# GpSimd's subtraction for the fifth pair-sum tile, moved from unit 1 to unit 0 of each block pair

**Profile.** The page is one execution under the profiler, slowest core; times in us unless marked ns, Lnnn a source line. Parts: engine busy times, 40 slices in busy tenths (PEclk is TensorE's granted clock), DMA queues, the critical chain, the costliest instruction groups (busy, mean ns, idle before and its releaser), DMA issues.

```text
span 1215.4 us, 17030 instructions
## 1 busy us (share of the span) xinstructions
PE 1190.5 (98%) x6517; PEld 486.9 (40%) x6517; DVE 1153.9 (95%) x557; ACT 648.9 (53%) x882; POOL 709.1 (58%) x721
## 2 busy tenths in 40 slices
PE   5999999999999999999999999999999999999998
PEld 5433443454434333333333333333333333333365
DVE  5789899998999999999999999999999999999994
ACT  3744354565554666556565555556655555665431
POOL 7757677858767574756657485665747562220202
PEclk7999999999999999999999999999999999999999
DMA  7699999999788787888878788887887987777730
GB/s 166 177 253 238 248 223 239 237 231 227 225 233 221 230 230 230 227 221 238 236 219 228 224 231 232 235 230 217 232 230 228 215 241 229 227 222 214 216 105 1
DMA packets 71226, 264.50 MB, mean 218 GB/s; under 512 B 28869, under 2 KB 37727, under 8 KB 40618
## 3 DMA queue, kind: packets, MB, share of 16 engines
q1 hardware_dynamic: 52632, 255.12, 75.4%
q0 software_dynamic: 15872, 4.09, 3.3%
q10 hardware_dynamic: 2642, 4.20, 1.5%
HBM read 259.14 MB, written 4.20 MB: 217 GB/s over the span
## 4 chain that ended last, share of the span: by engine, by line
PE 71%; POOL 14%; issue 8%; DVE 4%; ACT 1%; DMA 1%; POOLq 0%; ACTq 0%; DVEq 0%
PE accs L1020 53%; POOL emb L408 10%; PE l0w L973 7%; DVE prod L868 4%; PE l0w L933 3%; PE xe L1051 2%; PE xe L1029 2%; DMA emb<-in_tbl,idx 1%; PE l0w L916 1%; PE l0w L967 1%; POOL x3f L467 1%; POOL sq_last L427 1%; POOL zin L447 1%; PE accs L1016 0%; POOL zin L452 0%
## 5 line engine op out<-in xcount | busy, mean ns | idle before, releaser
L1020 PE MATMUL accs<-prod,w2s 128*64 128x512 f32 x2016 | 930.6, 594 | 0.7 <-DVE prod L868 0.5
L1020 PE MATMUL accs<-prod,w1s 128*64 128x512 f32 x2016 | 927.9, 593 | 0.0
L868 DVE TENSOR_TENSOR prod<-kept,xe 128x2048 f32<-128x2048 f32 x256 | 583.7, 2280 | 25.4 <-PE accs L1020 10.6
L868 DVE TENSOR_TENSOR prod<-kept,xp 128x2048 f32<-128x2048 f32 x256 | 582.9, 2278 | 7.2 <-ACT xp L628 7.2
L408 POOL DMA_INDIRECT emb<-in_tbl,idx x496 | 473.4, 954 | 173.8 <-issue 118.1
L1020 PEld LDWEIGHTS accs<-prod,w1s 128*64 128x64 f32 x2016 | 272.4, 137 | 430.3 <-issue 389.1
L1020 PEld LDWEIGHTS accs<-prod,w2s 128*64 128x64 f32 x2016 | 269.5, 137 | 40.7 <-issue 17.9
L603 ACT ACTIVATE sq<-l0w 128x1024 f32<-128x1024 f32 (+1 forms) x128 | 129.5, 1012 | 173.6 <-PE l0w L933 135.7
L973 PE MATMUL l0w<-sq,u 128*64 128x512 f32 x532 | 156.3, 593 | 4.2 <-ACT sq L603 3.8
L467 POOL TENSOR_TENSOR x3f<-x3f 64x512 f32<-64x512 f32 x31 | 39.5, 1276 | 177.9 <-ACT x3f L668 177.8
L651 ACT ACTIVATE xe<-accs 64x512 f32<-64x512 f32 (+1 forms) x130 | 73.1, 562 | 106.9 <-DVE prod L868 105.7
(11 more groups left out here) (122 smaller groups left out, 627.8 us busy)
## 6 DMA issues: line engine op xcount, KB each, us to landing
kept<-x_rows SPq DMA_DIRECT2D x252, 512.0 KB, 4.4
kept<-x_rows SPq DMA_DIRECT2D x450, 256.0 KB, 5.3
emb<-in_tbl,idx POOLq DMA_INDIRECT x496
x_rows<-x3f ACTq DMA_DIRECT2D x31, 128.0 KB
kept<-in_small SPq DMA_DIRECT2D x1, 562.5 KB
kept<-in_small SPq DMA_DIRECT2D x1, 546.9 KB
prod<-in_w_all SPq DMA_DIRECT2D x1, 512.0 KB, 7.0
w1s<-in_w SPq DMA_DIRECT2D x4, 128.0 KB
```

The source lines that it names most:

```text
L868: nc.vector.tensor_tensor(prod[layer][:, q % BUFS[layer], :, :], kept[:, q % KEPT, :, :], xp[layer][:, :].unsqueeze(1).to_broadcast([128, ...
L1020: last = mm(accs[64 * (layer - 1):64 * layer, s % 2, :], wk[layer][:, t, :], prod[layer][:, q % BUFS[layer], i, :], start=t == 0, stop=t = ...
```

**Starting point.**

| what | value |
|---|---|
| median of three runs | 1215.66 us (1215.57 to 1217.88) |
| the profiled execution | 1217.23 us, its span 1215.4 us |
| TensorE matmul busy | 1190.5 us, 98% |
| VectorE busy | 1153.9 us, 95% |
| ScalarE busy | 648.9 us, 53% |
| GpSimd busy | 709.1 us, 58% |
| `sq_last` on GpSimd (line 427) | 27 times, median 1292 ns |
| chain that ended last, by engine | TensorE 71%, GpSimd 14%, issue 8%, VectorE 4% |

**Task.**

```python
B, M, D = (2048, 32, 16)            # samples, fields, embedding width
e = stack([tbl_f[ids[:, f]] for f in range(32)], axis=1)       # (2048, 32, 16)
x0 = e; xk = x0; outs = []
for W in (W0, W1, W2):              # W0: (32, 32, 64), W1 and W2: (32, 64, 64)
    xk = relu(einsum('bmd,bhd,mhk->bkd', x0, xk, W))
    outs.append(sum(xk, axis=2))
z = concatenate(outs, axis=1)       # (2048, 192)
h = concatenate([z, dense_ctx], axis=1)
h = maximum(h @ W_top1 + b_top1, 0)
h = maximum(h @ W_top2 + b_top2, 0)
y = h @ W_top3
```

**Change tried.** The call of `halve_last` for a pair moves one unit ahead, from n % 8 == 1 to n % 8 == 0, with the pair's number unchanged (n // 8 is the same in both units). It stood behind the gathers of unit 0 and now stands ahead of them; it also stands ahead of the two split calls, which lie at other units. Its own waits, its operands and everything on the other engines are as they were.

```diff
                 if n == 14:
                     last_weights()
+                if n % 8 == 0 and HALVES <= n // 8 + 1 < PAIRS:
+                    halve_last(n // 8 + 1)
                 if 2 <= t < BT and n % 16 == SPLIT_AT[t][0] + 1:
                     split_rest(t)
                 if 2 <= t < BT and n % 16 == SPLIT_AT[t][1] + 1:
                     split_low(t)
-                if n % 8 == 1 and HALVES <= n // 8 + 1 < PAIRS:
-                    halve_last(n // 8 + 1)
                 due = min(13 * (n - 9) // 4, M + 5 * (n - 19) // 2, M + 2 * (n - 5), M * (BT - 2))
```

**After the run.** About level: a run takes 0.41% less time than it did.

The changed kernel takes 1212.40 us (median of ten runs, 1210.73 to 1216.09); the kernel before, run beside it, takes 1216.95 us (ten runs, 1214.32 to 1226.36). The ratio is 0.9959, with a 95% interval of 0.9942 to 0.9976: the change makes the kernel faster, by 5.0 us of 1217 as the ratio gives it, with 2.9 to 7.1 us in the interval (the two medians differ by 4.55 us).

The account below looks back on a forecast made before the run. It took the chain to run through GpSimd before about 373 us and almost only TensorE afterwards. A gain of 3.2 us, chosen between 2.0 and 4.7 us, gave a likeliest time of 1212.5 us, range 1210.5 to 1215.6 us.

Parts of the forecast that it names:

- Where it bounds: From about 373 us to the end, some 840 us, TensorE almost alone sets the pace; sooner GpSimd work gains nothing there.
- The mechanism: Before 373 us GpSimd is late every second pair; ScalarE waits 4.23 and 5.24 us, then VectorE and TensorE run short.
- The move's size: GpSimd's subtraction, put ahead of the gathers of unit 0, would start about 2.2 us sooner.
- The sum: Gain between 2.0 and 4.7 us, taken as 3.2 us, as other waits on VectorE keep a part.
- The lower one: Lower bound of the gain: TensorE's idle time in the two stretches around ScalarE's long waits, 2.0 us together.
- The upper one: Upper bound of the gain: twice 2.2 us off the two long waits plus 0.3 us, 4.7 us.
- The time itself: The whole kernel's likeliest time after the change, 1212.5 us, in a range of 1210.5 to 1215.6 us.
- Pair 6: ScalarE's wait near 226 us, only 0.30 us, counted as 0.3 us in the upper bound of the gain.
- The rival: In other pairs GpSimd waits before its gathers for an unready square: 1.5 us in two pairs, 1218.7 us; chance 0.04.

**Why the prediction was right.**

The main cause of the gain is that ScalarE, which works in order, stood 4 to 5 us in pairs 8 and 10 for GpSimd's subtraction, while TensorE waited for the squares that ScalarE was to make and the input of VectorE's next products stood behind them; the change cuts that wait to 2 us, TensorE no longer stands for the squares and VectorE no longer runs dry. It is shown from two sides: with the subtraction moved in pairs 6, 8 and 10 alone the stretch of pairs 8 to 10 took 106.85 us, as with all 27 moved (106.85 and 106.84 us), and with GpSimd's order left as it was but the square in its own buffer, so that ScalarE had nothing to wait for, it took 106.84 us. The kernel before took 110.91 and 109.95 us for it.

Where it bounds. The prediction held that from about 373 us on TensorE alone sets the pace, so that moving the subtraction there could return nothing. That was right: with the 24 other pairs moved, the ratio was 1.0002 (0.9984 to 1.0020), though eight waits of ScalarE of 1.3 to 2.2 us had vanished.

The mechanism. It said that GpSimd is late in every second pair behind the two output folds, that ScalarE waits, and that VectorE and then TensorE run short. That was right as far as it went, and one of two ways was missing. The way over VectorE goes by the ReLU that ScalarE makes next, the layer-2 input: VectorE stood 3.38 us for it in one trace of the kernel before and 2.59 us in the other (pair 8). But TensorE's idle time, which the prediction put behind VectorE's, was a direct wait for ScalarE's squares: 1.54 and 0.49 us in the first trace, 0.53 us twice in the second. Of the loss in pairs 8 to 10, 1.3 to 2.4 us arose at these squares and 1.7 us elsewhere, as far as the trace shows behind VectorE's late products; no run removed one of the two ways alone. The Trainium skill, "Perfetto Trace Analysis", section "Optimization Strategy", says that the most-contended engine can change from one regime of a kernel to the next. These traces agree: the chain of the kernel before goes by GpSimd up to the subtraction at 371.47 us and by TensorE from 373.93 us on, and the 750.8 us from pair 10 to 31 were shortened by none of the kernels with a moved subtraction.

The move's size. It said 2.2 us sooner; it is 2.40 us, about two gathers, measured from the fold. The waits fell from 4.23 and 5.24 us to 1.91 and 2.06 us, so the second one by 3.2 us, more than the move.

The sum. It took 3.2 us from bounds of 2.0 and 4.7 us and kept a part back for other waits on VectorE. The traces give 3.0 to 4.1 us in pairs 8 to 10, and the timed ratio 5.0 us (2.9 to 7.1). Both bounds had a fault that the runs show. The lower one was TensorE's idle time; but TensorE lost another 1.7 us while it counts as busy, in pair 9 for instance 0.43 us with no idle time at all. The upper one took each microsecond off a wait as a microsecond off the end; but a wait of about 5.2 us in pair 10 had cost TensorE only 1.3 us there (36.91 against 35.62 us), with 2.54 us of idle time on VectorE and 0.49 us on TensorE, and waits of 2 us cost nothing: with no such wait at all, the square in its own buffer, the stretch was no shorter. That no part was kept back is seen in the pairs after: 35.6 us each, the pace of the steady part.

The time itself. That 1212.40 us came so near the likeliest 1212.5 us is partly luck: the forecast took 3.2 us off 1215.66 us, while the kernel before ran at 1216.95 us beside the change and the gain was 5.0 us.

Pair 6. The 0.3 us put down to it were not shown. Its time goes, nearly in order, by how late a transfer lands: 34.98 us after a wait of 1.86 us, 35.64 after 3.45, 36.55 after 4.64, 38.73 after 6.34, 38.34 after 6.44, 38.94 after 6.55 and 41.07 us after 8.59, whichever order the subtraction has.

The rival. The time was to end slower if GpSimd, on time in the other pairs, stood before its gathers for a square that wasn't ready. It was ready: in the trace after, ScalarE ended the rounded square of pair 7 at 246.3 us and the subtraction started at 251.7 us, and GpSimd still idled 4.4 us ahead of the next split (5.5 and 4.5 us in the two traces of the kernel before), more than the 1.3 us by which the gathers came later.

What stays open is the size within its interval. The traces show 3.0 to 4.1 us, more where TensorE comes out of pair 7 early and stands longer for the squares, and the kernels with three pairs moved and with the own buffer gained 3.0 and 2.9 us by their ratios (up to 5.8 and 5.4 us in their intervals); that the full change's 5.0 us has anything besides in it was not shown, and the executions differ by some microseconds through transfers that land late.

**What to carry to other kernels.**

An in-order engine that is half idle can still hold up the one that sets the pace: look at who needs what it is about to make and at what stands behind its longest wait, not at the wait alone, and price the wait by what the bounding engine loses there, its time per pair and not only its idle time (here 5.2 us of wait cost 1.3 us, and 2 us cost nothing). A wait that comes back in every second pair need not cost the same each time: behind those of 4.2 to 5.3 us in two pairs TensorE lost 3.0 to 4.1 us, and eight of 1.3 to 2.2 us cost nothing that shows. Find the stretch where the bounding engine loses time first, and compare its length in several traces. A buffer of its own and an earlier producer are two cures for the same wait; the first also shows which wait it was.

**What the runs showed of the hardware beside that.**

While the DMA engines have no idle time, the landing of the same transfer differs from one execution to the next, and one place of this kernel passes it on. ScalarE's copy of a kept row in pair 6 (line 612 or 614), in the kernel after, in its second trace, and with the 24 other pairs moved:

```profile
220.07 1.90 ACT L612 COPY kept<-kept 32x2048 f32<-32x2048 f32 x1 [1.86 <-DMA kept<-x_rows]
```

```profile
227.42 1.90 ACT L612 COPY kept<-kept 32x2048 f32<-32x2048 f32 x1 [6.55 <-DMA kept<-x_rows]
```

```profile
229.90 1.90 ACT L614 COPY kept<-kept 32x2048 f32<-32x2048 f32 x1 [8.59 <-DMA kept<-x_rows]
```

The DMA share of the stretch from 180 to 216 us was 1.01 to 1.04 in all seven traces, against about 0.8 in the steady part, and pair 6 took 35.0 to 41.1 us. In three of the four traces with a wait of over 6 us the granted clock fell as well: behind 1.93 to 4.17 us in which TensorE had stood idle for the squares, it was 0.59 to 0.76 in the lowest stretch of 4 us, part of it at 1.2 instead of 2.4 GHz. In the fourth, with the own buffer, it stayed at 1.00 behind an idle time of 2.02 us, and pair 6 took 38.34 us after a wait of 6.44 us, against 38.73 us after 6.34 us. In the second trace of the kernel before, the share was 1.03 again from 535 to 571 us, and from pair 13 to pair 17 TensorE took 4.1 us longer than in the first. That spread of 6 us is more than the change is worth, and a single pair of traces would have put 2.7 us of chance (2.02 us ahead of pair 5, 0.66 us in pair 6) down to the change.
